# Second attention's scores in a decoder layer: four groups of 32 array rows instead of two of 64

**Trace summary.** The page is one execution under the profiler, slowest core; times in us unless marked ns, Lnnn a source line. Parts: engine busy times, 40 slices in busy tenths (PEclk is TensorE's granted clock), DMA queues, the critical chain, the costliest instruction groups (busy, mean ns, idle before and its releaser), DMA issues.

```text
span 334.1 us, 10416 instructions
## 1 busy us (share of the span) xinstructions
PE 307.2 (92%) x3806; PEld 249.4 (75%) x3806; DVE 255.4 (76%) x686; ACT 199.9 (60%) x432; POOL 121.3 (36%) x179
## 2 busy tenths in 40 slices
PE   7898999999999999999999999999999898788490
PEld 6766777888788868886888687868786777586380
DVE  0676487978787988788879887888788786767775
ACT  2566475647565756565655566557567648778550
POOL 4014324342524261527151706171615240244243
PEclk9799999999999999999999999999999999979878
DMA  7440065000100010001000100000000000000011
GB/s 206 119 116 18 0 171 159 18 2 18 33 16 0 16 31 16 0 16 31 16 4 16 28 16 15 16 16 16 16 16 2 2 0 5 1 10 24 18 34 47
DMA packets 18198, 10.86 MB, mean 33 GB/s; under 512 B 4544, under 2 KB 17984, under 8 KB 18176
## 3 DMA queue, kind: packets, MB, share of 16 engines
q1 hardware_dynamic: 17632, 10.09, 10.9%
q10 hardware_dynamic: 416, 0.29, 0.3%
q0 software_dynamic: 128, 0.20, 0.3%
HBM read 9.51 MB, written 1.06 MB: 32 GB/s over the span
## 4 chain that ended last, share of the span: by engine, by line
PE 42%; DVE 25%; issue 14%; ACT 7%; POOL 6%; DMA 2%; POOLq 1%; DVEq 1%; SPq 0%
PE AV L982 7%; PE TR L1194 5%; PE AV L983 5%; PE AV L984 5%; PE G L1051 5%; DVE s L638 4%; DVE s L685 4%; DVE mx L680 4%; DVE mx L645 3%; ACT at L391 3%; PE SC L1224 2%; DMA w<-in_WqT 2%; POOL p L537 2%; DVE vbd L692 2%; ACT s L315 2%
## 5 line engine op out<-in xcount | busy, mean ns | idle before, releaser
L558 POOL TENSOR_TENSOR rs<-ve,half 128x1 f32<-128x1 f32 x16 | 8.8, 550 | 113.3 <-DVE ve L828 113.3
L537 POOL TENSOR_TENSOR p<-s,rc 128x512 f32<-128x512 f32 x32 | 33.4, 1044 | 41.0 <-DVE rc L663 40.9
L298 ACT ACTIVATE Y<-AV 128x512 f32<-128x512 f32 x48 | 28.6, 597 | 28.7 <-PE AV L984 27.1
L315 ACT ACTIVATE s<-s 128x512 f32<-128x512 f32 x32 | 20.0, 630 | 28.0 <-DVE s L685 27.9
L528 POOL TENSOR_TENSOR kbd<-ktb,headmask 128x512 f32<-128x512 f32 x32 | 32.7, 1044 | 7.8 <-ACT ktb L307 7.8
L1194 PE MATMUL TR<-wo,at 128*64 128x128 f32 x512 | 31.5, 276 | 3.8 <-ACT at L391 2.7
L1194 PEld LDWEIGHTS TR<-wo,at 128*64 128x64 f32 x512 | 27.6, 137 | 7.5 <-ACT at L391 7.5
L1025 PE MATMUL SC<-Y,xts 128*64 128x256 f32 x256 | 31.4, 386 | 0.7 <-ACT Y L298 0.7
L1166 PEld LDWEIGHTS AV<-pt,V 64*64 64x64 f32 x1024 | 28.3, 134 | 3.8 <-issue 2.7
L1166 PE MATMUL AV<-pt,V 64*64 64x64 f32 x1024 | 30.5, 221 | 0.0
L982 PE MATMUL AV<-xhi,mhi 128*128 128x256 f32 x96 | 30.1, 314 | 0.0
(11 more groups left out here) (168 smaller groups left out, 762.3 us busy)
## 6 DMA issues: line engine op xcount, KB each, us to landing
ctxt<-in_ctxT SPq DMA_DIRECT2D x8, 128.0 KB, 2.2
xk<-in_x SPq DMA_DIRECT2D x8, 128.0 KB, 2.1
w<-in_W SPq DMA_DIRECT2D x1, 1024.0 KB, 5.8
wsel<-in_W2T SPq DMA_DIRECT2D x1, 1024.0 KB, 5.7
out_x<-x SPq DMA_DIRECT2D x16, 64.0 KB, 1.5
xt_in<-in_xTr SPq DMA_DIRECT2D x7, 128.0 KB, 2.7
xts<-in_xT SPq DMA_DIRECT2D x7, 128.0 KB, 2.3
w<-in_WkT SPq DMA_DIRECT2D x2, 256.0 KB, 4.2
```

The costliest lines, as they stand in the source:

```text
L298: A(Y[:, :, u, :], y_bank(u).rearrange("p (a t) -> p a t", a=2), ACT.Copy).then_inc(s["y_sb"], 1)
L315: A(s2[:, J * hh:J * hh + J], s2[:, J * hh:J * hh + J], ACT.Exp).then_inc(s["s2_exp"], 1)
L537: pl.tensor_tensor(p1[:, js, :, :].rearrange("p j b k -> p (j b) k"), s1[:, js, :, :].rearrange("p j b k -> p (j b) k"), rc1[:, js, :].rea ...
```

**Timings so far.**

| | before |
|---|---|
| time, median of 3 runs | 336.29 us (335.63 to 336.74) |
| time of the profiled execution | 336.26 us |
| span of the profile | 334.1 us |
| TensorE matmuls busy | 307.2 us (92%) |
| VectorE busy | 255.4 us (76%) |
| ScalarE busy | 199.9 us (60%) |
| GpSimd busy | 121.3 us (36%) |
| chain that ended last, TensorE / VectorE / issue | 42% / 25% / 14% |

**Computes.**

```python
x = _layernorm(x + _L0_attn_ref(x, ...))           # first attention, 16 heads of 64
x = _layernorm(x + _L0_xattn_ref(x, ctx, ctx, ...)) # second attention, 16 heads of 8
x = _layernorm(x + _L0_ffn_ref(x, ...))            # one of 8 experts for each group of sequences

# inside _L0_xattn_ref
sim = jnp.einsum('bnid,bnjd->bnij', bq, bk)        # d = 8, queries scaled by 8 ** -0.5
sim = jnp.where(full_mask, sim, jnp.finfo(sim.dtype).min)
attn = jax.nn.softmax(sim, axis=-1)
out = jnp.einsum('bnij,bnjd->bnid', attn, bv)
```

**Change tried.** The expanded keys now repeat each key feature for the 4 heads of its group of 32 features (`RG = 4`), so that a matmul has 32 rows and 256 columns, and there are 8 matmuls instead of 4. The four groups write the first half of one bank each: groups 0 and 1 to TR, groups 2 and 3 to SC. Each mask operation of VectorE reads two half banks. With TR in use, TensorE's transposes of the first attention's probabilities wait for the first mask of the tile before, and the first scores of the next tile wait for the second mask. On VectorE the order is now residual, first mask, variance, second mask, norm; it was residual, variance, first mask, norm, second mask.

```diff
--- before.py
+++ after.py
@@ -34,6 +34,7 @@
 PT = 2 * P
 H, HD = 16, 64
 J = H // 2
+RG = H // 4
 XD = D // H
 BUCKETS, MAX_DIST = 32, 128
 NREL = 2 * S - 1
@@ -106,7 +107,7 @@
         ident = sb("ident", [P, P])
         causal = sb("causal", [P, S])
         window = sb("window", [P, S])
-        headmask = sb("headmask", [P, J])
+        headmask = sb("headmask", [P, RG])
         w0flag = sb("w0flag", [P, 1])
         onehot = sb("onehot", [BUCKETS, NREL])
         table = sb("table", [BUCKETS, H])
@@ -156,7 +157,7 @@
         x1t = sb("x1t", [P, D])
         qs = sb("qs", [P, P])
         ktb = sb("ktb", [P, P])
-        kbd = sb("kbd", [P, 2, J, S])
+        kbd = sb("kbd", [P, 2, RG, S])
         vbd = sb("vbd", [P, 2, 2, J, 2 * VW])
         s2 = sb("s2", [P, H, S])
         mx2, corr, den, rc2 = (sb(n, [P, H]) for n in ("mx2", "corr", "den", "rc2"))
@@ -526,8 +527,8 @@
                 need(pool, s["s2_ps"], 2 * t)
                 for b in range(2):
                     pl.tensor_tensor(kbd[:, b, :, :],
-                                     ktb[:, b * S:(b + 1) * S].unsqueeze(1).broadcast_to([P, J, S]),
-                                     headmask[:, :].unsqueeze(2).broadcast_to([P, J, S]), ALU.mult
+                                     ktb[:, b * S:(b + 1) * S].unsqueeze(1).broadcast_to([P, RG, S]),
+                                     headmask[:, :].unsqueeze(2).broadcast_to([P, RG, S]), ALU.mult
                                      ).then_inc(s["kbd_ok"], 1)
 
             def normalise1(t, hh):
@@ -671,8 +672,9 @@
             def mask2(t, hh):
                 dve.wait_ge(s["s2_ps"], 2 * t + hh + 1)
                 need(dve, s["pt2_ps"], 2 * t)
-                v.tensor_tensor(s2[:, heads(hh), :], SC[:, hh, :].rearrange("p (h k) -> p h k", h=J),
-                                maskadd[:, bass.ds(t, 1), :].broadcast_to([P, J, S]), ALU.add
+                v.tensor_tensor(s2[:, heads(hh), :].rearrange("p (g h) k -> p g h k", g=2),
+                                (TR, SC)[hh][:, :, 0:RG * S].rearrange("p g (h k) -> p g h k", h=RG),
+                                maskadd[:, bass.ds(t, 1), :].unsqueeze(1).broadcast_to([P, 2, RG, S]), ALU.add
                                 ).then_inc(s["s2_in"], 1)
 
             def max2(t, hh):
@@ -714,10 +716,12 @@
                 v.tensor_tensor(on[:, :, :], o[:, :, 0:XD], rc2[:, :].unsqueeze(2).broadcast_to([P, H, XD]), ALU.mult
                                 ).then_inc(s["on_ok"], 1)
 
-            def variance2(t, c):
+            def residual2(t, c):
                 dve.wait_ge(s["wox_ps"], t + 1)
                 dve.wait_ge(s["x1b_ok"], t + 1)
                 v.tensor_tensor(z2[:, :], G[:, 1, 0:D], x1b[:, c, :], ALU.add).then_inc(s["z2_ok"], 1)
+
+            def variance2(t):
                 dve.wait_ge(s["z2_ok"], t + 1)
                 v.bn_stats(st2[:, :], z2[:, :]).then_inc(s["st2_ok"], 1)
                 dve.wait_ge(s["st2_ok"], t + 1)
@@ -853,13 +857,15 @@
                 if nxt:
                     recip1(t + 1, 1)
                 if prev:
-                    variance2(t - 1, 1 - c)
+                    residual2(t - 1, 1 - c)
+                mask2(t, 0)
+                if prev:
+                    variance2(t - 1)
                 if nxt and not fill:
                     b2_out(1)
-                mask2(t, 0)
+                mask2(t, 1)
                 if prev:
                     norm2(t - 1)
-                mask2(t, 1)
                 if nxt:
                     value_block(t + 1, 1 - c)
 
@@ -955,7 +961,8 @@
             tile(1, 7, expert(7))
             out_norm(NT - 1)
             tile(2, 8, expert(8))
-            variance2(NT - 1, 1)
+            residual2(NT - 1, 1)
+            variance2(NT - 1)
             tile(3, 9, expert(9))
             norm2(NT - 1)
             tile(4, 10, expert(10))
@@ -1018,7 +1025,7 @@
                     y_unit(q, f + 2)
 
             def scores1_half(t, c, hh):
-                need(pe, s["s2_in"], 2 * t - 2 + hh - 1)
+                need(pe, s["s2_in"], 2 * t - 2)
                 for b in range(2):
                     for par in range(2):
                         dst = SC[par * S:(par + 1) * S, hh, :].rearrange("p (j b k) -> p j b k", j=4, b=2)
@@ -1120,7 +1127,12 @@
 
                     scores1(t + 1, 1 - c, lambda hh: pe.wait_ge(s["s1_in"], hh + 1))
 
-                transposes(TR, lambda j: p1[:, j, :, :].rearrange("p b k -> p (b k)"), lambda hh: pe.wait_ge(s["p1_ok"], 2 * t + hh + 1), s["pt1_ps"])
+                def p1_ready(hh):
+                    pe.wait_ge(s["p1_ok"], 2 * t + hh + 1)
+                    if prev and hh == 0:
+                        pe.wait_ge(s["s2_in"], 2 * t - 1)
+
+                transposes(TR, lambda j: p1[:, j, :, :].rearrange("p b k -> p (b k)"), p1_ready, s["pt1_ps"])
                 if not isinstance(t, int) or t >= 2:
 
                     if final:
@@ -1213,17 +1225,19 @@
 
                 pe.wait_ge(s["q_ok"], t + 1)
                 pe.wait_ge(s["kbd_ok"], 2 * (t + 1))
-                for hh in range(2):
-                    if nxt:
-                        pe.wait_ge(s["s1_in"], 2 * t + 3 + hh)
-                    elif hh == 1:
+                for g in range(RG):
+                    if g == 2 and nxt:
+                        pe.wait_ge(s["s1_in"], 2 * t + 4)
+                    elif g == 2:
                         pe.wait_ge(s["lg_sb"], 2)
-                    apart(pe, s["wait_apart"])
-                    dims = slice(hh * S, (hh + 1) * S)
+                    if g % 2 == 0:
+                        apart(pe, s["wait_apart"])
+                    dims = slice(g * 32, (g + 1) * 32)
                     for b in range(2):
-                        last = mm(SC[b * S:(b + 1) * S, hh, :], qs[dims, b * S:(b + 1) * S],
+                        last = mm((TR, SC)[g // 2][b * S:(b + 1) * S, g % 2, 0:RG * S], qs[dims, b * S:(b + 1) * S],
                                   kbd[dims, b, :, :].rearrange("p j k -> p (j k)"), start=True, stop=True)
-                    last.then_inc(s["s2_ps"], 1)
+                    if g % 2 == 1:
+                        last.then_inc(s["s2_ps"], 1)
                 if fill and not odd:
                     for u in (6, 7):
                         pe.wait_ge(s["y_sb"], 8 * (q + 1) + u - 1)
@@ -1298,7 +1312,7 @@
                 if t < 2:
                     pe.wait_ge(s["h_sb"], 2 * FC * (t + 3))
                 elif t < 4:
-                    pe.wait_ge(s["s2_in"], 2 * NT + t - 3)
+                    pe.wait_ge(s["s2_in"], 2 * NT)
                 for f in range(FC):
                     pe.wait_ge(s["h_sb"], 2 * FC * t + 2 * f + 2)
                     for b in range(2):
@@ -1313,6 +1327,7 @@
                     pe.wait_ge(s["x2t_sb"], NT - 1)
 
             down(0)
+            pe.wait_ge(s["s2_in"], 2 * NT - 1)
             up(4)
             pe.wait_ge(s["x2_ok"], NT - 1)
             nc.tensor.transpose(G[:, 1, 0:P], x2s[:, :], ident[:, :]).then_inc(s["x2t_ps"], 1)
@@ -1387,7 +1402,7 @@
         "causal": np.tile((pos[:, None] >= pos[None, :]).astype(np.float32), (2, 1)),
         "window": np.tile(np.where((pos[:, None] < S // 2) & (pos[None, :] >= S // 2), -2 * NEG, -NEG
                                    ).astype(np.float32), (2, 1)),
-        "headmask": ((row[:, None] // XD) % J == np.arange(J)[None, :]).astype(np.float32),
+        "headmask": ((row[:, None] // XD) % RG == np.arange(RG)[None, :]).astype(np.float32),
         "w0flag": np.where(row % S < S // 2, S // 2, 0).astype(np.float32).reshape(P, 1),
     }
     nc = bacc.Bacc("TRN2", target_bir_lowering=False, num_devices=1)
```

**Outcome.** The kernel now needs 1.6% less time.

The changed kernel takes 330.81 us (330.34 to 331.59, 4 runs) against 336.07 us for the kernel before, measured beside it: a ratio of 0.9844, 95% interval 0.9817 to 0.9871, or 5.3 us less.

The account below looks back on a forecast made before the run. The prediction took the kernel to be bound by a chain passing between TensorE and VectorE. Eight even tiles at -0.4 us and eight odd at +0.5 made +0.8 us: 337 us, no change, range 332 to 342.

Parts of the forecast that it names:

- Even tiles, "about 0.4 us, not 0.8": Second scores' matmuls save about 0.4 us, VectorE's subtraction 0.4 us; in series with each other's engine, only about 0.4 gained.
- Odd tiles, "nothing from the shorter keys there": In odd tiles GpSimd's key work slides with the norm, so no gain was counted from shorter keys.
- Odd tiles, the later norm, "+0.5 us": Norm behind the second mask ends near 190.04 instead of 188.96; the transpose reading it starts about 0.5 us later.
- Even tiles, the later norm is covered: In even tiles two more score units lie between and cover the norm's delay, so no loss was counted.
- The strongest way to slower: 32-row matmuls do not overlap eightfold, scores still take 1.2 us, odd tiles lose 0.9: 343.5 us; chance of slower 0.38.
- The sum: Over the whole kernel, eight even tiles at -0.4 us and eight odd tiles at +0.5 us make +0.8 us.

Follow-up runs that it names:

- with the keys started later: The kernel before, keys at full length, but GpSimd waits with a tile's keys until VectorE has done both second-attention subtractions of the tile before: 333.60 us, ratio 0.9918.

**Why the prediction was wrong.**

Below, an interval is the time from the start of one tile's second scores on TensorE to that of the next tile's, and a pair is the interval from an even to an odd tile plus the one back to an even tile: 32.76 us before, 32.04 after.

**The main cause.** The kernel became 5.3 us faster since two savings nearly add up, and a loss that comes with them is smaller. Expanded keys of half the columns no longer hold up VectorE's first subtraction of the second attention: it took 1.07 us in one step of a pair and 1.52 us in the other, and takes 0.68 to 0.69 us now. Shorter keys alone, put into the old kernel, brought 331.7 us, 0.69 us for each pair of tiles. The scores' matmuls hold TensorE for 0.61 us instead of 1.19; they alone, with long keys and VectorE's old order, brought 332.8 us, 0.57 us for each pair. Both with the old order brought 329.35 us, 1.11 us for each pair. VectorE's new order gives 0.39 us for each pair back, which leaves 0.72 us, and over the thirteen intervals from the scores of tile 0 to those of tile 13, seven of them from even to odd, 5.0 us. The keys weigh the more for the new order: the changed kernel with long keys took 339.3 us, 0.82 us more for each pair.

**Even tiles, "about 0.4 us, not 0.8": wrong, they gained 0.75.** Two things failed. The matmuls were sized at 0.75 to 0.8 us and took 0.61; all eight do overlap. And the two savings were said to lie in series with each other's engine so that only one counts. In the interval from even to odd, the matmuls alone gave 0.56 us, the keys alone 0.20, and both, in the old order, 0.73: they follow one another in time, scores on TensorE first, then VectorE's subtraction, and each shortens the step by a part of its own. That this comes near the 0.8 us which the prediction set aside is partly chance: it had 0.4 us for each of the two, and they gave 0.56 and 0.20.

**Odd tiles, "nothing from the shorter keys there": the step that failed most.** It was argued that GpSimd's keys slide with the norm, and nothing was counted for them. The larger of the two delays, 1.52 us against 0.68, stood in just this step, in none of the rows that the prediction went by. With short keys in the old kernel the interval from odd to even fell by 0.49 us. In the changed kernel the keys do slide, from 3.53 to 4.54 us behind the start of the scores, and do still overlap the subtraction (keys from 188.56 for 1.64 us, subtraction from 189.04), but now GpSimd is the one that stands: its two operations take 1.64 us instead of 1.18, and the subtraction its 0.69.

**Odd tiles, the later norm, "+0.5 us": right in mechanism and nearly in size.** The transpose that reads the norm stands 0.64 us for it; taking the old order back made the interval from odd to even 0.41 us shorter. Since the keys gave about as much in the same interval, it came out at 16.66 us against 16.63, and the loss cannot be seen without that run.

**Even tiles, the later norm is covered: right, beside short keys.** The old order changed the interval from even to odd by 0.02 us only. With long keys the new order made it 0.53 us longer (16.10 against 15.57): the later norm pushed the keys further into the subtraction, which the prediction did not consider.

**The strongest way to slower: did not happen,** as its condition, no eightfold overlap, did not hold. Issuing the matmuls twice, which puts TensorE's time for the scores at 1.27 us, shows that the price would have been of that kind: 342.2 us.

**The sum.** Predicted were -0.4 and +0.5 us for the two intervals, measured -0.75 and +0.03.

What stays open lies outside the loop and nearly cancels: the kernel after starts its first scores 0.9 us later, takes 0.7 us more for the last two intervals (35.39 against 34.65 us), and needs 1.6 us less from the last scores to the end (45.6 against 47.2 us). Between 5 and 40 us of the span TensorE's granted clock was 0.90 in the trace after and 0.95 in the one before, which may be part of the first. No run took these parts by themselves.

**What to carry to other kernels.**

When a change makes an operation on GpSimd shorter, look in every step of the loop for a VectorE operation of two SBUF inputs that takes longer than its usual time: the excess is the most that the change can give back (here 0.69 of 1.23 us for each pair came back), even where GpSimd stands idle most of the span. If such an operation cannot be made shorter, one wait that moves it beside operations that read PSUM or reduce can get a good part of the same gain (3.0 of the 4.8 us here). And when a change also reorders an engine's list to make room, time the reordering by itself: here it took back a third of what the rest had won in the loop (0.39 of 1.11 us for each pair).

**What the runs showed of the hardware.**

GpSimd and VectorE hold each other up by whole operations, and either can be the one that waits. The subtraction (two inputs in SBUF) took 0.68 us alone, and 1.07, 1.39 and 1.52 us when it came up while GpSimd was writing keys. In the kernel before it ended 0.55 us after the keys in both steps (176.45 and 177.00, 192.27 and 192.82), as if it had begun only with their end. The odd steps of the kernel after show the reverse: GpSimd's second key operation, which comes up while the subtraction runs, took 1.07 us where the shortest was 0.61. A reduction and an addition with one input in PSUM kept their times beside the same GpSimd operation: two reductions took 1.28 us beside the keys in the kernel before (from 174.73), 1.27 us elsewhere, and the addition at 176.36, with the keys started later, 0.68 us. An operation of 16 columns with scalars went from 0.23 to 0.73 us in that run. The Trainium skill states this in "SBUF — State Buffer", section "Who interferes with whom": a VectorE instruction with two SBUF inputs contends with a GpSimd instruction that reads SBUF, one in a two-port mode contends with GpSimd as well, and who comes first keeps the shared ports for the whole instruction. These traces agree in all of these cases; that the 16-column operation was in a two-port mode is not shown by any row.

Eight matmuls of 32 rows and 256 columns, each group of rows in a bank of its own, ran in 0.61 us where four of 64 rows and 512 columns took 1.19. The Trainium skill's "TensorEngine Tiling (Array Packing)", section "Available Configurations", lists this shape with eight independent tiles. The traces agree: the records of the scores to the one PSUM tensor start at 184.02, those to the other at 184.05, and each lot takes 0.45 us.
